# Attention norms: the Newton steps of the key and query norms move from VectorE to GpSimd, and the score scale into the query tables

### What does this kernel compute?

```python
def _rms_norm(x, w):
    v = jnp.mean(jnp.square(x.astype(jnp.float32)), axis=-1, keepdims=True)
    return (w * (x.astype(jnp.float32) * jax.lax.rsqrt(v + EPS))).astype(x.dtype)
...
q = (draft_hidden @ Wq.T).reshape(bsz, draft_len, H, HD)
q = _rms_norm(q, q_norm_w).transpose(0, 2, 1, 3)
...
k = _rms_norm(k, k_norm_w).transpose(0, 2, 1, 3)
...
q = _rope(q, draft_position_ids)
k = _rope(k, full_position_ids)
...
scores = jnp.einsum('bhqd,bhkd->bhqk', q, k) * SCALE
```

### What was edited?

VectorE keeps two instructions of each unit's norm: the mean, and a seed that is now one instruction (the shift by one bit is a multiplication by -0.5 in the same instruction). GpSimd runs the three iterations, in eleven instructions, right before it scales the unit's keys and queries. The scale of the scores is no longer multiplied into the reciprocal roots of the queries, but once into the query norm's weights, from which the query tables of cosines and sines are made. ScalarE's next squares wait for the mean instead of for the finished roots. The one-instruction seed also serves the layer norms elsewhere in the kernel.

```diff
@@ -51,8 +51,7 @@
 
 def newton_seed(dve, link, y, v):
 
-    link(dve.tensor_scalar(y.bitcast(I32), v.bitcast(I32), 1, None, ALU.logical_shift_right))
-    link(dve.tensor_scalar(y.bitcast(I32), y.bitcast(I32), -1, 0x5F3759DF, ALU.mult, ALU.add))
+    link(dve.tensor_scalar(y.bitcast(I32), v.bitcast(I32), -0.5, float(0x5F3759DF), ALU.mult, ALU.add))
 
 
 def newton_iteration(dve, link, y, v, t):
@@ -513,6 +512,7 @@
                 pair = k.Z[:, 2 * n:2 * n + 2, :]
                 dve.tensor_tensor(pair, pair, banks[n][:, :].rearrange("p (i d) -> p i d", i=2), ALU.add).then_inc(added, 1)
 
+            link(dve.tensor_scalar(qw[:, :], qw[:, :], SCALE, None, ALU.mult))
             link(dve.tensor_scalar(nqw[:, :], qw[:, ROT:HD], -1.0, None, ALU.mult))
             link(dve.tensor_scalar(nkw[:, :], kw[:, ROT:HD], -1.0, None, ALU.mult))
             dve.wait_ge(trig_ready, 2)
@@ -768,6 +768,7 @@
         m.kv_in = sem("t_kv_in")
         m.proj_done, m.proj_copied, m.v_hi, m.v_lo = sem("t_proj_done"), sem("t_proj_copied"), sem("t_v_hi"), sem("t_v_lo")
         m.sq_done, m.newton_step, m.rstd_ready = sem("t_sq_done"), sem("t_newton_step"), sem("t_rstd_ready")
+        m.mean_ready, m.seed_ready = sem("t_mean_ready"), sem("t_seed_ready")
         m.rope_step, m.roped, m.scaled, m.turned = sem("t_rope_step"), sem("t_roped"), sem("t_scaled"), sem("t_turned")
         m.t_hi, m.t_lo = sem("t_t_hi"), sem("t_t_lo")
         m.score_done, m.bias_ready, m.exp_done = sem("t_score_done"), sem("t_bias_ready"), sem("t_exp_done")
@@ -776,7 +777,7 @@
         m.inv_step, m.out_done, m.acc_done = sem("t_inv_step"), sem("t_out_done"), sem("t_acc_done")
         kvbuf = k.kvbuf.rearrange("p (t g d) -> p t g d", t=NT, g=KVH)
         PASSES = ((0, 0), (0, 1), (1, 0))
-        NEWTON = 1 + 2 + 3 * 3
+        STEPS_PER_NORM = 11
         ALL = UNITS * TILES
         GROUPS = ALL // REP
         LAST = ALL + 10
@@ -990,7 +991,7 @@
 
                 act.wait_ge(m.proj_copied, 3 * n + j + 1)
                 at_least(act, m.sq_done, 3 * n + j)
-                at_least(act, m.rstd_ready, n)
+                at_least(act, m.mean_ready, n)
                 for t in range(TPB if j == 0 else REP):
                     x = raw_kv[n % 2][:, t, 0:HD] if j == 0 else raw_q[j - 1][:, t, :]
                     i = t if j == 0 else TPB + REP * (j - 1) + t
@@ -1082,22 +1083,13 @@
         def _(dve):
             link = chain(dve, dve_step)
 
-            def newton(n, part):
-
-                count = [NEWTON * n + (0, 6, 9)[part]]
-
-                def step(ins):
-                    count[0] += 1
-                    ins.then_inc(m.newton_step, 1)
-                    dve.wait_ge(m.newton_step, count[0])
-                if part == 0:
-                    dve.wait_ge(m.sq_done, 3 * n + 3)
-                    at_least(dve, m.scaled, 3 * n)
-                    step(dve.tensor_scalar(nw_v[:, :], ssq[:, :], 1.0 / HD, 1e-6, ALU.mult, ALU.add))
-                    newton_seed(dve, step, nw_y[:, :], nw_v[:, :])
-                newton_iteration(dve, step, nw_y[:, :], nw_v[:, :], nw_t[:, :])
-                if part == 2:
-                    dve.tensor_scalar(nw_y[:, TPB:ROWS], nw_y[:, TPB:ROWS], SCALE, None, ALU.mult).then_inc(m.rstd_ready, 1)
+            def seed(n):
+
+                dve.wait_ge(m.sq_done, 3 * n + 3)
+                at_least(dve, m.scaled, 3 * n)
+                dve.tensor_scalar(nw_v[:, :], ssq[:, :], 1.0 / HD, 1e-6, ALU.mult, ALU.add).then_inc(m.mean_ready, 1)
+                dve.wait_ge(m.mean_ready, n + 1)
+                dve.tensor_scalar(nw_y[:, :].bitcast(I32), nw_v[:, :].bitcast(I32), -0.5, float(0x5F3759DF), ALU.mult, ALU.add).then_inc(m.seed_ready, 1)
 
             def add_routed(i, j):
 
@@ -1221,8 +1213,7 @@
             for t in range(TILES + 7):
                 prepare(0, t)
             z_low(0)
-            for part in range(3):
-                newton(0, part)
+            seed(0)
             for j in range(3):
                 turned_lo(0, j)
             maximum(0)
@@ -1245,13 +1236,9 @@
                     G = (T - 11) // 4
                     accumulate(G, 0) if T == 4 * G + 11 else accumulate(G, 1)
                 if t == 7 and u + 2 < UNITS:
-                    newton(u + 2, 0)
-                if u == 0 and t in (1, 2):
-                    newton(1, t - 1)
-                    if t == 2:
-                        newton(1, 2)
-                if t in (0, 1) and 0 < u < UNITS - 1:
-                    newton(u + 1, t + 1)
+                    seed(u + 2)
+                if T == 1:
+                    seed(1)
                 b = u // KVH + 1
                 if b < B and u % KVH < 2 and T % (2 * TILES) < TILES + 7:
                     prepare(b, u % KVH * TILES + t)
@@ -1293,6 +1280,24 @@
                 pool.wait_ge(m.rope_step, R + 1)
                 pool.tensor_tensor(roped_x[j][:, :, :], rope_c[:, 0:w, :], rope_s[:, 0:w, :], ALU.add).then_inc(m.roped, 1)
 
+            def newton(n):
+
+                count = [STEPS_PER_NORM * n]
+
+                def step(ins):
+                    count[0] += 1
+                    ins.then_inc(m.newton_step, 1)
+                    pool.wait_ge(m.newton_step, count[0])
+                y, v, t = nw_y[:, :], nw_v[:, :], nw_t[:, :]
+                pool.wait_ge(m.seed_ready, n + 1)
+                for part in range(3):
+                    step(pool.tensor_tensor(t, y, y, ALU.mult))
+                    step(pool.tensor_tensor(t, t, v, ALU.mult))
+                    step(pool.tensor_scalar(t, t, -0.5, 1.5, ALU.mult, ALU.add))
+                    if part < 2:
+                        step(pool.tensor_tensor(y, y, t, ALU.mult))
+                pool.tensor_tensor(y, y, t, ALU.mult).then_inc(m.rstd_ready, 1)
+
             def scale(n, j):
 
                 R = 3 * n + j
@@ -1315,12 +1320,14 @@
                     gather(b, n)
             for j in range(3):
                 rope(0, j)
+            newton(0)
             for j in range(3):
                 scale(0, j)
             values_lo(0)
             for j in range(3):
                 rope(1, j)
             for u in range(UNITS - 1):
+                newton(u + 1)
                 scale(u + 1, 0)
                 scale(u + 1, 1)
                 if u + 2 < UNITS:
```

### What did one profiled run look like?

One profiled execution on the slowest core, in us unless ns is written; L12 is line 12 of the kernel. 1 busy time (PEld: TensorE's weight loads), 2 busy tenths in 40 slices (PEclk: granted clock), 3 DMA queues, 4 the chain that ended last, 5 costly groups with the idle time before them and its releaser, 6 DMA issues. The chain is left out here.

```text
span 913.5 us, 13212 instructions
## 1 busy us (share of the span) xinstructions
PE 689.7 (75%) x3670; PEld 556.0 (61%) x3670; DVE 625.2 (68%) x1430; ACT 423.3 (46%) x1168; POOL 401.8 (44%) x446
## 2 busy tenths in 40 slices
PE   1027784989880578899888999889999877758995
PEld 1024433767660456677777777777777765547994
DVE  5978532322233368988999889998888995756755
ACT  1003373222220366676656776667677651524431
POOL 1300762332327667665556655455565320350440
PEclk8557797999995789999989999999999997888998
DMA  8364494897949522422244232333302212251423
GB/s 347 135 239 164 167 354 178 267 296 252 307 155 345 192 81 104 142 88 81 97 150 150 81 108 69 125 127 128 123 19 100 85 46 100 72 182 37 115 65 128
DMA packets 70260, 137.05 MB, mean 150 GB/s; under 512 B 6941, under 2 KB 49711, under 8 KB 68528
## 3 DMA queue, kind: packets, MB, share of 16 engines
q1 hardware_dynamic: 62000, 120.06, 38.0%
q0 software_dynamic: 4944, 12.61, 3.8%
q10 hardware_dynamic: 3248, 3.56, 1.2%
HBM read 92.26 MB, written 44.87 MB: 150 GB/s over the span
## 5 line engine op out<-in xcount | busy, mean ns | idle before, releaser
L1019 ACT ACTIVATE prob<-score_bank,neg_max 128x512 f32<-128x512 f32 x128 | 87.6, 685 | 36.8 <-DVE neg_max L1189 35.8
L1189 DVE TENSOR_REDUCE neg_max<-score_bank 128x1 f32<-128x512 f32 x128 | 87.3, 682 | 7.8 <-PE score_bank L902 7.7
L1302 POOL TENSOR_TENSOR roped<-roped,nw_y 128x512 f32<-128x512 f32 (+1 forms) x48 | 43.0, 911 | 100.5 <-DVE nw_y L1100 100.5
L910 PE MATMUL prob_bank<-ident,prob 128*128 128x128 f32 x512 | 77.4, 274 | 4.9 <-DVE probT1l L1195 2.5
L910 PEld LDWEIGHTS prob_bank<-ident,prob 128*128 128x128 f32 x512 | 64.4, 142 | 23.3 <-issue 6.5
L707 DVE TENSOR_TENSOR ehid<-eup,egate 128x256 f32<-128x256 f32 x32 | 13.6, 425 | 82.2 <-ACT egate L686 82.2
L1290 POOL TENSOR_TENSOR rope_c<-raw_q,cos_q 128x512 f32<-128x512 f32 x32 | 41.8, 1306 | 58.9 <-PE pt_bank L893 54.7
L1218 DVE SCALAR_TENSOR_TENSOR X<-out_bank,inv,X 128x256 f32<-128x256 f32 x128 | 61.4, 480 | 6.2 <-PE out_bank L935 4.0
L656 PE MATMUL eup<-exT,w 128*128 128x256 f32 x256 | 64.5, 397 | 0.8 <-ACT exT L683 0.6
L362 POOL DMA_INDIRECT xbuf<-b_h,b_send x32 | 35.2, 1099 | 60.4 <-DVE b_send L503 51.0
L1294 POOL TENSOR_TENSOR roped<-rope_c,rope_s 128x512 f32<-128x512 f32 (+1 forms) x48 | 53.2, 1108 | 3.8
(11 more groups left out here) (473 smaller groups left out, 2191.6 us busy)
## 6 DMA issues: line engine op xcount, KB each, us to landing
arena<-wparts SPq DMA_DIRECT2D x16, 1536.0 KB, 6.9
c_wo<-wparts SPq DMA_DIRECT2D x16, 1024.0 KB, 5.4
wparts<-b_parts SPq DMA_DIRECT2D x16, 640.0 KB, 3.3
xbuf<-zeros SPq DMA_DIRECT2D x8, 1024.0 KB, 16.1
w<-in_w SPq DMA_DIRECT2D x32, 256.0 KB, 3.8
ex<-xbuf SPq DMA_DIRECT2D x32, 256.0 KB, 4.2
ybuf<-ey SPq DMA_DIRECT2D x32, 256.0 KB, 3.1
wall<-in_attention_w SPq DMA_DIRECT2D x4, 1280.0 KB, 11.0
```

Of the source, the lines that this page charges most:

```text
L910: ins = pe.transpose(prob_bank[T % 2][:, c * P:(c + 1) * P], prob[T % 4][:, c * P:(c + 1) * P], k.ident[:, :])
L1019: act.activation(prob[T % 4][:, :], score_bank[T % 2][:, :], ACT.Exp, bias=neg_max[:, i:i + 1], accum_out=total[:, i:i + 1]).then_inc(m.ex ...
L1189: dve.tensor_reduce(neg_max[:, T % RING:T % RING + 1], score_bank[T % 2][:, :], AX, ALU.max, negate=True).then_inc(m.bias_ready, 1)
L1302: pool.tensor_tensor(roped_x[j][:, :, :], roped_x[j][:, :, :], nw_y[:, lo:hi].unsqueeze(2).to_broadcast([P, hi - lo, HD]), ALU.mult)\
```

### How fast was the old version?

| | |
|---|---|
| time, median of 3 (lowest, highest) | 911.75 us (911.71, 914.25) |
| profiled execution: its time, its span | 915.32 us, 913.5 us |
| busy over the span | PE 689.7, VectorE 625.2, ScalarE 423.3, GpSimd 401.8 us |
| attention, 525 to 550 us: busy of 25 us | PE 23.20, VectorE 20.52, ScalarE 17.48, GpSimd 14.22 us |
| granted TensorE clock, 525 to 550 us | 1.00 |
| row-scaling on GpSimd, line 1302 | 43.0 us in 48 instructions; 100.5 us idle before them |

### What happened to the run time?

New time over old: 0.9752, so faster.

| | before | after |
|---|---|---|
| time, median (lowest, highest) | 913.0 us (911.71, 917.78), 4 runs | 891.39 us (887.36, 896.62), 4 runs |
| profiled execution: its time, its span | 915.32, 913.5 us | 889.73, 888.0 us |
| busy: PE, VectorE, ScalarE, GpSimd | 689.7, 625.2, 423.3, 401.8 us | 684.0, 586.4, 421.6, 442.8 us |

The ratio is 0.9752, 95% interval [0.9711, 0.9793]: faster by 2.5%.

What follows compares the result with a forecast made beforehand. The prediction took VectorE, gapless at each turn between attention units, as the limit. It summed 18 us of TensorE's waits plus 2 us of smaller gaps, less 1 us, to 19 us saved, and predicted 893 us, between 884 and 903.

Steps and rivals of the forecast that it cites:

- VectorE as the limit at the turn: Attention stage, between units: VectorE works without a gap and TensorE, with work for 23.2 of 25 us, stands still for it.
- The work that leaves VectorE: Each attention unit: second seed instruction, nine iteration instructions and the scale leave VectorE, 2.2 us a unit, 30 us for 14.
- GpSimd's price: Each attention unit: eleven short GpSimd instructions, about 0.3 us each with waiting, 3.3 us, in a 6.9 us idle gap.
- The second wait: Attention stage, 340 to 720 us: TensorE's 6.1 us wait for keys GpSimd has yet to scale, counted among the savings.
- The loss at the start: First attention unit, where nothing overlaps: a loss of about 1 us.
- The sum: Attention stage: 18 us of TensorE's two waits, plus 2 us of smaller gaps, less 1 us for the first unit: 19 us.
- two named waits of TensorE: 340 to 720 us: 15.3 us for the turned probabilities' low part, 6.1 for scaled keys; 18 of 21.4 us counted saved.
- smaller gaps: Attention stage: small gaps behind VectorE, 2 us counted as saved.
- Where the work stands: Each unit: TensorE's wait for the low part of the turned probabilities, 15.3 us in total, stands just behind the first Newton part.
- The way to the other side: At GpSimd's former gap: steps of 0.7 us or more stretch VectorE's remaining work, keys come late, 916 us; slower 0.04.

### Why the prediction held, and where its sum did not

The cause of the 2.5% is VectorE's time at the turn from one attention unit to the next. With ten of the eleven removed instructions put back on VectorE as work that nothing reads, and GpSimd still making the roots early, the kernel took 1.0039 [1.0016, 1.0061] times the time of the kernel before: the gain was gone. With that work left off VectorE and the keys held back instead, the kernel kept about three quarters of the gain.

**VectorE as the limit at the turn: right.** The prediction read this from a VectorE timeline without gaps and from TensorE's waits, though TensorE had the larger busy time. In eleven units at full clock in both kernels the length fell by 19.3 us and VectorE's busy time by 21.4 us. A busy share would have named TensorE (23.2 of 25 us).

**The work that leaves VectorE: right, a little small.** The prediction put 2.2 us a unit. The Newton block's six groups of instructions were busy for 46.5 us over 16 units, the seed that stays for 5.3 us, so 2.6 us a unit. The steady block that was read had steps of 0.17 us; beside a running rotary step of GpSimd the same instructions took up to 1.3 us. The mean still shows it: it starts at 614.94 us and takes 0.95 us, to 615.89, and GpSimd's instruction that runs beside it ends at 615.86 (614.58 and 1.28 us); without a neighbour the mean takes 0.16 us. The Trainium skill, page "SBUF — State Buffer", section "Who interferes with whom", says that VectorE and GpSimd share a pair of ports, and that a VectorE instruction in a mode that uses both of its ports, which one of the mean's kind can enter, and a GpSimd instruction lock each other out for a whole instruction; by that rule the mean waits for GpSimd's end, and the trace agrees: 615.89 against 615.86 us.

**GpSimd's price: right.** The prediction gave 0.3 us a step and 3.3 us a unit, from the slope between two larger forms. Measured in a steady unit: 0.20 to 0.21 us an instruction, 0.29 us from start to start, 3.44 us for the eleven. The scaling came 3.1 us earlier (4.68 us after the mean instead of 7.75).

**The second wait: wrong.** The prediction counted TensorE's 6.1 us of waiting for the scaled keys among the savings. In the trace after it is 7.6 us. The small waits of the later units are gone, but for the keys of the second and third unit TensorE waits 4.2 and 3.4 us, where it stood 2.7 and 1.4 us before. GpSimd's gap ahead of these two scalings was 3.3 and 3.6 us before, not 6.8, and its Newton steps, queued behind rotary steps, take 3.9 and 3.4 us, so the scaling starts 0.8 and 0.3 us later after the mean. TensorE also gets there 1.6 and 1.8 us sooner after the mean, which is the larger part of the longer waits. And the earlier keys are the smaller part of the gain: with the scaling held back until TensorE waited 18.5 us for the keys, the kernel still took 0.9814 [0.9772, 0.9856] of the time before, about three quarters of the gain.

**The loss at the start: too small.** The prediction allowed 1 us for the first unit. From its mean to its scaling the first unit took 6.71 us before and 8.49 after, 1.8 us more, and TensorE waited 8.7 us for its keys instead of 7.0. What this costs in time is not shown: from the first mean to the third it is 43.3 us before and 44.8 after, but 42.1 to 45.3 us in the five runs made from the kernel after.

**The sum: close in its total by luck, not right in its terms.** It was 18 us from two named waits of TensorE, 2 us of smaller gaps, less 1 us. The two waits fell from 21.4 to 10.4 us, by 11 us, or by 14 with the 2.7 us that stood just ahead of the stretch counted. The times differ by 21.6 us (the medians) and by 25.5 us (the two traces), so the rest is not 2 us but 8 to 14. One term was too large and the other too small, and the two errors nearly cancelled. The step that failed was to take the waits listed for TensorE's matmuls as the measure of what VectorE holds up. VectorE also held up TensorE's weight loads (21.0 us of waits for the same low part before, 4.5 after) and ScalarE, whose exponentials waited 31.5 us for the maximum before and 15.3 after. These overlap and do not add up. They fit a delay that goes round a ring of three engines, of which TensorE's matmul waits are one view; no run takes the ring apart. A better estimate starts from the prediction's other figure, the work that leaves VectorE: its busy time fell by 38.8 us over the whole kernel, and in the eleven units at full clock nine tenths of what it lost came off the length.

**Where the work stands, which the prediction spoke of only for the first part: half right.** With the first part of the Newton work alone put back on VectorE, ahead of the low part that TensorE needs, a plain unit, one without layer norm or input to prepare, rose from 24.24 to 25.04 us; with the second and third part alone, almost twice the work but behind it, to 24.46 us. In six units in which VectorE also prepares a layer norm or splits an input the second and third part cost 1.46 us a unit, as much as their own length. So standing behind the wait does not make work free. That it is cheap where VectorE catches up before it is needed again fits the plain units, but is not shown: in one that only splits an input (u = 6) VectorE is idle for 4.6 of 25.5 us, and the same work cost 1.56 us.

**The way to the other side: it did not come.** It was that GpSimd's steps of 0.7 us or more would stretch the rest of VectorE's small instructions and bring the keys late. The steps took 0.21 us, 0.29 from start to start. The mean became longer, from 862 to 931 ns on average, 1.1 us over 16 units. The Trainium skill, page "Perfetto Trace Analysis", section "Optimizing Scalar/DVE Operations", warns that moving work between these two engines might not help, because they share a port. Here it helped by 2.5%, so for a chain of instructions this short the warning did not come true.

Open: the run with the work back on VectorE was 0.4% slower than the kernel before, not equal to it. Of the 3.1 us between the two traces, 3.0 lie ahead of the first mean (it starts at 312.48 us, in the kernel before at 309.47), and from the first mean to the end the two differ by 0.1 us. The kernel after and the five runs made from it have the same code there and reach the first mean between 307.6 and 312.8 us; the traces do not show whether the 0.4% is more than this spread.

### What carries over to other kernels?

Where an engine runs for several microseconds without idle time and others wait behind it, work taken off it there can be worth nearly its own length though another engine has the larger busy share (here 19.3 us of length for 21.4 us of work in eleven units); the waits listed for one other engine understated it. Short dependent chains on small tiles can go to an engine that idles for their result anyway (here 11 steps of 0.29 us into a gap of 6.9 us). Look at the start of the pipeline by itself, where the receiving engine has less of a gap or none (0.9, 3.3 and 3.6 us for the first three units), and look for instructions that can be dropped outright before any are moved: here two of eleven brought almost a third of the gain.

### What did the runs show of the hardware beside this?

A chained step on a 128x10 tile cost 0.29 us from start to start on GpSimd and 0.21 us on VectorE, so for tiles this small the two engines are close, while a 128x512 rotary product takes GpSimd 1.3 us. The mean, on the same small tile, took VectorE 0.16 us with no GpSimd instruction beside it:

```profile
590.22 0.16 DVE L1090 TENSOR_SCALAR nw_v<-ssq 128x10 f32<-128x10 f32 x1
```

In thirteen of the sixteen units of the kernel after it took 0.94 to 1.69 us, and each time it ended 0.02 to 0.06 us after the end of an arithmetic step of GpSimd.
